# Attention: q and k split by the upper halves of their float32 words, the first rest on POOL, parts in two buffers, k stored three times, V in four banks, early loads

**Profiler page.** How to read it: one execution, slowest core, us unless ns; L and a number is a source line. 1 busy time by engine, 2 the same in 40 slices (tenths; PEclk the granted TensorE clock), 3 DMA queues, 4 the chain that set the end, 5 groups by cost and what they waited for, 6 DMA issues and landing times.

```text
span 2742.8 us, 78483 instructions
## 1 busy us (share of the span) xinstructions
PE 2126.9 (78%) x32776; PEld 1444.1 (53%) x32776; DVE 1608.3 (59%) x2944; ACT 1360.0 (50%) x3028; POOL 696.4 (25%) x852
## 2 busy tenths in 40 slices
PE   1687255999999999974884168566999999994873
PEld 0577222455555555543774167423777777773773
DVE  6300576888888888865003930255777777768103
ACT  1433231777777777763332332142666666663321
POOL 0477300000000000002775157500011001100673
PEclk8799666999999999986997579865999999996897
DMA  3456313011111111102555122322111111101224
GB/s 97 128 170 164 98 52 91 27 32 33 32 33 33 33 33 33 32 21 77 178 169 149 46 50 74 107 67 77 42 43 42 40 42 43 42 29 46 60 82 120
DMA packets 150406, 189.80 MB, mean 69 GB/s; under 512 B 38176, under 2 KB 108736, under 8 KB 149952
## 3 DMA queue, kind: packets, MB, share of 16 engines
q1 hardware_dynamic: 131648, 147.33, 18.0%
q0 software_dynamic: 18432, 37.79, 5.3%
HBM read 133.66 MB, written 46.14 MB: 66 GB/s over the span
## 4 chain that ended last, share of the span: by engine, by line
PE 50%; DVE 22%; POOL 13%; issue 7%; DMA 5%; SPq 2%; ACT 1%; POOLq 0%; DVEq 0%; ACTq 0%
PE ps L790 26%; PE ps L868 12%; DVE rowmax L1315 8%; POOL results L937 7%; POOL work L928 6%; PE ps L707 3%; PE ps L719 3%; DMA work<-tokens_in,token_of 2%; DVE sums L1036 1%; DVE xnT L1159 1%; DVE x L1225 1%; PE ps L811 1%; DMA k_parts<-parts 1%; SPq L379 1%; DVE xn L1236 1%
## 5 line engine op out<-in xcount | busy, mean ns | idle before, releaser
L613 ACT ACTIVATE work<-ps 128x512 f32<-128x512 f32 (+3 forms) x1792 | 900.8, 552 | 421.8 <-PE ps L790 421.0
L1315 DVE TENSOR_REDUCE rowmax<-ps 128x1 f32<-128x1024 f32 (+7 forms) x1024 | 968.1, 986 | 216.2 <-PE ps L790 206.5
L790 PE MATMUL ps<-qs,ks 128*32 128x512 bf16 (+3 forms) x7168 | 665.6, 357 | 0.1
L868 PE MATMUL ps<-work,vr 128*32 128x256 f32 (+1 forms) x7424 | 642.5, 351 | 1.7 <-ACT osb L601 1.2
L790 PE MATMUL ps<-ks,qs 96*32 96x512 bf16 (+3 forms) x7168 | 623.7, 365 | 19.4 <-DMA ks<-k_parts 15.7
L974 POOL TENSOR_TENSOR mp<-mf,nil 8x128 bf16<-8x128 f32 x128 | 57.1, 446 | 1413.9 <-DVE mf L1323 1413.9
L928 POOL DMA_INDIRECT work<-tokens_in,token_of x288 | 280.3, 973 | 418.7 <-DVE token_of L1179 331.8
L790 PE MATMUL ps<-cbf 128*32 128x128 bf16 x4096 | 346.9, 221 | 0.0
L868 PEld LDWEIGHTS ps<-work,vr 128*32 128x32 f32 x7424 | 273.8, 109 | 113.2 <-issue 23.8
L790 PEld LDWEIGHTS ps<-qs,ks 128*32 128x32 bf16 x7168 | 249.7, 96 | 152.0 <-ACT work L613 17.1
L790 PEld LDWEIGHTS ps<-ks,qs 96*32 96x32 bf16 x7168 | 223.5, 96 | 189.8 <-DVE rowmax L1315 86.4
(11 more groups left out here) (172 smaller groups left out, 1660.4 us busy)
## 6 DMA issues: line engine op xcount, KB each, us to landing
wts<-in_experts SPq DMA_DIRECT2D x80, 578.0 KB, 3.9
qs<-q_parts SPq DMA_DIRECT2D x128, 144.0 KB
ks<-k_parts SPq DMA_DIRECT2D x128, 144.0 KB
work<-results SPq DMA_DIRECT2D x64, 256.0 KB, 5.2
k_parts<-parts SPq DMA_DIRECT2D x80, 128.0 KB, 2.4
tokens_in<-xn SPq DMA_DIRECT2D x8, 1024.0 KB, 5.1
wts<-in_experts SPq DMA_DIRECT2D x16, 512.0 KB, 3.8
q_parts<-parts SPq DMA_DIRECT2D x48, 128.0 KB, 2.4
```

What stands on the lines that cost most here:

```text
L613: nc.scalar.activation(ws[:, kt, hf * BLK + lo:(hf + 1) * BLK], ps[:, g % 3, lo:BLK], ACT.Exp, scale=s.scale).then_inc(s.exp_done, 1)
L790: mm = nc.tensor.matmul(ps[own, bank, c0:c1], weights[:, own], moving, start=start, stop=stop, skip_group_check=True)
L868: mm = nc.tensor.matmul(ps[VM * j:VM * (j + 1), 7, c0 * P:QW], vr[:, slot, kt * VW:kt * VW + VM], moving[:, j, c0:, :], start=kt == 0, sto ...
L1315: return v.tensor_reduce(rowmax[:, (r + 2) % RING, q:q + 1], wide, AX.X, ALU.max)
```

**Timings so far.**

| what | value |
| --- | --- |
| median of three runs | 2744.38 us |
| profiled execution, time | 2744.59 us |
| profiled execution, span | 2742.8 us |
| busy PE / DVE / ACT / POOL | 2126.9 / 1608.3 / 1360.0 / 696.4 us |
| granted TensorE clock, mean | 0.882 |
| 372 to 446 us (8 blocks, first attention): PE / DVE / ACT / POOL busy, clock | 39.63 / 54.98 / 20.97 / 0.00 us, 0.75 |
| one block of it on DVE: L1277, L1279, L1284, L1256, L1263, for q and for k | 0.76, 0.76, 0.70, 0.69, 0.70 us |
| one store issued on SP (L379) | 0.60 us |
| V in the first attention (PE L781, its last DVE copy L1308 ends) | 446.24 to 454.33 us |
| V in the second (L781, L1310) | 1877.35 to 1888.69 us |
| first max piece of a head, first / second attention | 461.34 / 1895.87 us |
| 1980 to 2300 us (head loop, second attention): PE / DVE / ACT busy, clock | 313.39 / 231.71 / 202.92 us, 1.00 |

**Task.**

```python
def _L0_attn_ref(x, Wq, bq, Wk, bk, Wv, bv, Wo, bo):
    q = _rope(split(x @ Wq + bq)); k = _rope(split(x @ Wk + bk)); v = split(x @ Wv + bv)
    scores = einsum('bhnd,bhmd->bhnm', q, k) / sqrt(d)
    return merge(softmax(scores) @ v) @ Wo + bo

def _L1_attn_ref(x, W_dq, W_uq, W_dkv, W_uk, W_uv, W_o):
    c_q, c_kv = x @ W_dq, x @ W_dkv                     # to 32 features
    Q, K, V = c_q @ W_uq, c_kv @ W_uk, c_kv @ W_uv      # back to 16 heads of 8
    scores = where(causal, einsum('bqhd,bkhd->bhqk', Q, K) / sqrt(8), -inf)
    return merge(softmax(scores) @ V) @ W_o

x = x + 0.5 * _L0_ffn_ref(_layernorm(x)); x = x + _L0_attn_ref(_layernorm(x)); x = x + 0.5 * _L0_ffn_ref(_layernorm(x))
x = x + 0.5 * _L1_ffn_ref(_layernorm(x)); x = x + _L1_attn_ref(_layernorm(x)); x = x + 0.5 * _L1_ffn_ref(_layernorm(x))
```

**Modification.** In short: part 0 and part 1 are now the upper 16 bits of the float32 words (a bfloat16 view with stride two), not rounded copies, so the first rest no longer waits for ACT's copy; POOL computes it. DVE keeps the q or k itself and part 2. The parts have two buffers (by the block's parity). SP stores q and k three times each (k had five), and a head's k is loaded by three transfers, each repeating one part, where it had one. V uses four PSUM banks. The first four heads' q and k are loaded right behind the last stores, ahead of V. In the first attention PE projects block 0 before the last two groups of transposes. The 8 max pieces are taken in the order of falling size: nothing changes where all have 1024 keys (first attention), and in the causal one the order is reversed, largest first. Only declarations of semaphores are left out of the diff.

```diff
--- before.py
+++ after.py
@@ -56,9 +56,8 @@
 NO_ROOM = float(2 * SLOTS)
 CONST_COLS = 4 * P + 2 * E + TILES[0] + P + 2 * HALVES + 2 * NT
 HOT_CHUNKS = 4
-LOADS = 2
+LOADS = 1 + PARTS
 MAX_PARTS = 2
-STORED = ((0, 1, 2), (0, 1, 2, 0, 1))
 
 
 class Steps:
@@ -97,8 +96,8 @@
 
 
     def __init__(self, keys, turn_after, out_after):
-        self.keys = keys
-        local = [("max", q) for q in range(NKT)]
+        self.keys, self.order = keys, sorted(range(NKT), key=lambda q: -keys[q])
+        local = [("max", q) for q in self.order]
         local.insert(out_after, ("out", 0))
         local.insert(turn_after, ("turn", 0))
         self.local, self.per = local, len(local)
@@ -321,7 +321,7 @@
         bv, bo, wo = sb("bv", [P, D]), sb("bo", [P, D]), [sb(f"wo_{k}", [P, D]) for k in range(2)]
         wd = sb("wd", [P, 2, 32])
         wu = sb("wu", [32, 3, D])
-        parts = sb("parts", [P, 2, PARTS, BLK], BF16)
+        parts = sb("parts", [P, 2, 2, PARTS, BLK], BF16)
         vall = sb("vall", [P, HEADS, NKT, VW])
         qs = sb("qs", [P, RING, N], BF16)
         ks = sb("ks", [P, RING, N], BF16)
@@ -338,7 +338,7 @@
         ps = ctx.enter_context(nc.psum_tensor("ps", [P, 8, BLK], F32))
 
         qp = nc.dram_tensor("q_parts", [HEADS, PARTS * DH, N], BF16).ap()
-        kp = nc.dram_tensor("k_parts", [HEADS, len(STORED[1]) * DH, N], BF16).ap()
+        kp = nc.dram_tensor("k_parts", [HEADS, PARTS * DH, N], BF16).ap()
 
         xd = nc.dram_tensor("tokens_in", [T, D], F32).ap()
 
@@ -367,27 +367,30 @@
             return 4 * ((j + 1) % 2) + w if s.kind == "attn0" else w + j % 2
 
 
+        def upper(k):
+
+            return qk_f[:, k, :].bitcast(BF16).rearrange("p (t two) -> p t two", two=2)[:, :, 1]
+
         def sp_attention(sp, s):
 
-            for j in range(NB):
+            for m in range(2 * NB):
+                j, w = m // 2, m % 2
                 b, c0 = j // 2, (j % 2) * BLK
-                for w, dst in ((0, qp), (1, kp)):
-
-                    sp.wait_ge(s.parts_ready, 2 * j + w + 1)
-                    d = dst[b * H:(b + 1) * H, :, c0:c0 + BLK].rearrange("h (a d) t -> a h d t", d=DH)
-                    for place, a in enumerate(STORED[w]):
-                        sp.dma_start(d[place], parts[:, w, a, :]).then_inc(s.parts_out[w], 16)
-
-            for w in range(2):
-                sp.wait_ge(s.parts_out[w], 16 * NB * len(STORED[w]))
+
+                sp.wait_ge(s.upper_out, 2 * m + 2)
+                sp.wait_ge(s.third_out, m + 1)
+                d = (qp, kp)[w][b * H:(b + 1) * H, :, c0:c0 + BLK].rearrange("h (a d) t -> a h d t", d=DH)
+                for a in range(PARTS):
+                    sp.dma_start(d[a], parts[:, j % 2, w, a, :]).then_inc(s.parts_out[2 * (j % 2) + w], 16)
 
             def load(n, slot):
 
                 q_src = qp[bass.ds(n, 1), :, :].rearrange("o p t -> (o p) t")
-                k_one = kp[bass.ds(n, 1), 0:PARTS * DH, :].rearrange("o p t -> (o p) t")
-                k_src = bass.AP(k_one.tensor, k_one.offset, [[DH * N, PARTS], [N, PARTS * DH], [1, N]])
                 sp.dma_start(qs[0:KQ, slot, :], bcast(q_src, 0, PARTS)).then_inc(s.qk_in[slot], 16)
-                sp.dma_start(ks[0:KQ, slot, :], k_src).then_inc(s.qk_in[slot], 16)
+                for a in range(PARTS):
+                    k_src = kp[bass.ds(n, 1), a * DH:(a + 1) * DH, :].rearrange("o p t -> (o p) t")
+                    sp.dma_start(ks[a * PARTS * DH:(a + 1) * PARTS * DH, slot, :],
+                                 bcast(k_src, 0, PARTS)).then_inc(s.qk_in[slot], 16)
 
             def load_v(n, slot):
                 v_src = vall[:, bass.ds(n, 1), :, :].rearrange("p o k d -> p (o k d)")
@@ -415,10 +418,13 @@
                     load_v(n + RING, r % RING)
 
 
+            for r in range(RING):
+                load(r, r)
             sp.wait_ge(s.v_evac, NB)
             for r in range(RING):
-                load(r, r)
                 load_v(r, r)
+            for w in range(4):
+                sp.wait_ge(s.parts_out[w], 16 * PARTS * NB // 2)
             max_rows(0, 0)
             max_rows(1, 1)
             rounds(step)
@@ -586,13 +592,14 @@
                 if s.kind == "attn1" and j + 1 < NB:
                     compressed(j + 1)
                 for w in range(2):
-                    for a in range(2):
-
-                        act.wait_ge(s.r_ready, 4 * j + 2 * w + a + 1)
-                        if a == 0 and j >= 1:
-
-                            act.wait_ge(s.parts_out[w], 16 * len(STORED[w]) * j)
-                        nc.scalar.copy(parts[:, w, a, :], qk_f[:, 2 + 2 * w + a, :]).then_inc(s.p_copied, 1)
+                    m = 2 * j + w
+                    if j >= 2:
+
+                        act.wait_ge(s.parts_out[2 * (j % 2) + w], 16 * PARTS * (j // 2))
+                    act.wait_ge(s.qk_ready, m + 1)
+                    nc.scalar.copy(parts[:, j % 2, w, 0, :], upper(2 + 2 * w)).then_inc(s.upper_out, 1)
+                    act.wait_ge(s.rest_ready, m + 1)
+                    nc.scalar.copy(parts[:, j % 2, w, 1, :], upper(3 + 2 * w)).then_inc(s.upper_out, 1)
 
             def evacuate(n, slot):
 
@@ -740,17 +747,27 @@
             bodies(engine_loop(pe), s.tiles // s.body, body)
 
         def pe_attention(pe, s):
-            pe_transposes(pe, s, lambda g: None)
             xb = lambda j: xnT[:, j * BLK:(j + 1) * BLK]
+
+            def project_qk(j):
+                for w in range(4):
+                    mm = nc.tensor.matmul(ps[:, qkv_bank(s, j, w), :], wqkv[:, w, :], xb(j), start=True, stop=True)
+                mm.then_inc(s.qkv_done, 1)
+
+            def early(g):
+                if s.kind == "attn0" and g == HB:
+
+                    pe.wait_ge(s.tr_evac, NB * s.k + 1)
+                    project_qk(0)
+
+            pe_transposes(pe, s, early)
             pe.wait_ge(s.tr_evac, NB * (s.k + 1))
             if s.kind == "attn0":
-                for j in range(NB):
+                for j in range(1, NB):
                     if j >= 2:
 
                         pe.wait_ge(s.qkv_free, 2 * (j - 1))
-                    for w in range(4):
-                        mm = nc.tensor.matmul(ps[:, qkv_bank(s, j, w), :], wqkv[:, w, :], xb(j), start=True, stop=True)
-                    mm.then_inc(s.qkv_done, 1)
+                    project_qk(j)
             else:
                 def compress(j):
                     if j >= 1:
@@ -773,12 +790,12 @@
 
             pe.wait_ge(s.qkv_free, 2 * (NB - 1))
             for j in range(NB):
-                if j >= 2:
-                    pe.wait_ge(s.v_evac, j - 1)
+                if j >= 4:
+                    pe.wait_ge(s.v_evac, j - 3)
                 for t in range(TPB):
                     c = (j * TPB + t) * P
                     lhs, rhs = (xnT[:, c:c + P], wqkv[:, 4, :]) if s.kind == "attn0" else (ckv[:, c:c + P], wu[:, 2, :])
-                    mm = nc.tensor.matmul(ps[:, 6 + j % 2, t * P:(t + 1) * P], lhs, rhs, start=True, stop=True)
+                    mm = nc.tensor.matmul(ps[:, 4 + j % 4, t * P:(t + 1) * P], lhs, rhs, start=True, stop=True)
                 mm.then_inc(s.v_done, 1)
             pe.wait_ge(s.v_evac, NB)
             pe.wait_ge(s.qkv_free, 2 * NB)
@@ -793,7 +810,7 @@
 
             def head_max(i, r, bank, q):
                 slot, keys = (r + 2) % RING, s.pieces.keys[q]
-                if q == 0:
+                if q == s.pieces.order[0]:
 
                     pe.wait_ge(s.qk_in[slot], 16 * LOADS * (s.slot0 + i * (ROUND // RING) + (r + 2) // RING + 1))
                 for c in range(0, keys, BLK):
@@ -964,6 +981,15 @@
             v = nc.gpsimd
             st = Steps(pool, s.pool_step)
             link = st.link
+            for m in range(2 * NB):
+                w = m % 2
+                if m >= 2:
+
+                    pool.wait_ge(s.upper_out, 2 * m - 2)
+                    pool.wait_ge(s.third_out, m - 1)
+                pool.wait_ge(s.qk_ready, m + 1)
+                v.tensor_tensor(qk_f[:, 3 + 2 * w, :], qk_f[:, 2 + 2 * w, :], upper(2 + 2 * w),
+                                ALU.subtract).then_inc(s.rest_ready, 1)
 
             def split_max(n, par, slot):
 
@@ -1249,19 +1275,14 @@
                         dve.wait_ge(s.z_scaled, j + 1)
                         link(v.tensor_tensor(x[:, t, :], x[:, t, :], z[:, t, :], ALU.add))
 
-            def first_rest(s, m):
-
-                w = m % 2
-                dve.wait_ge(s.p_copied, 2 * m + 1)
-                v.tensor_tensor(qk_f[:, 3 + 2 * w, :], qk_f[:, 2 + 2 * w, :], parts[:, w, 0, :],
-                                ALU.subtract).then_inc(s.r_ready, 1)
-
             def third_part(s, m):
-                w = m % 2
-                dve.wait_ge(s.r_ready, 2 * m + 2)
-                dve.wait_ge(s.p_copied, 2 * m + 2)
-                v.tensor_tensor(parts[:, w, 2, :], qk_f[:, 3 + 2 * w, :], parts[:, w, 1, :],
-                                ALU.subtract).then_inc(s.parts_ready, 1)
```

(36 more changed lines are left out.)

**Predicted.** Bounds: store landing and ACT's copy in both prologues (9.16, 8.01 us a block), three last reductions in the second head loop (8.84 us a head). Terms 32 + 30 + 16 us, first loop 0: total 78 us, 2667 us, range 2632 to 2700.

**Outcome.** Run time went down by 3.5%.

The changed kernel takes 2647.07 us (2643.21 to 2650.68), beside 2744.72 us for the kernel before: ratio 0.9645, 95% interval 0.9628 to 0.9661, 98 us less. The profiled executions span 2742.8 and 2641.4 us (that of the changed kernel was the shortest of its four, so the two traces lie 101.4 us apart and not 98).

| stretch | before, us | after, us | less |
| --- | --- | --- | --- |
| first attention, up to its first max piece (461.34, 422.07 us) | 461.3 | 422.1 | 39.3 |
| of it: eight blocks, first q operation to V's first copy | 72.8 | 45.9 | 26.9 |
| of it: V's first copy to the first max piece | 15.8 | 8.6 | 7.2 |
| its head loop and both feed-forward stages | 1339.1 | 1336.4 | 2.7 |
| second attention: transposes to first max piece | 95.4 | 68.4 | 27.1 |

The account below looks back on a forecast made before the run.

Parts of the forecast that it names:

- the prologues' landing leaves the chain and DVE is left: Both attentions' prologues: two buffers and three k stores free the chain of the store's landing; 32 us and 30 us less.
- DVE's operations, one after another: First attention's prologue: DVE's 2 x 2.92 us a block, about 6.3 us with waits between dependent operations; eight blocks save 23 us.
- V with the loads: First attention's prologue: early q and k loads save 4 us; four V banks and the early projection about 5.
- two buffers as the cause: First attention's prologue: two buffers and three k stores take the landing off the chain, from 9.16 us a block.
- the loop's term: Second attention's head loop: largest pieces first take 3.10 us of DVE off the chain, PE takes over: 0.25 us a head, 16 us.
- The forecast's rival: Head's start: largest maxima meet widest scores, PE, ACT, DVE wait; 2 us more a head, 128 us, 2810 us; slower: chance 0.03.
- The second attention's blocks: Second attention's prologue: a block from 8.01 to about 5.3 us, held by PE's low clock, ACT's copies or SP; 22 us.

**Why the prediction was right, and where its terms were off.**

**The main cause.** The kernel went from 2744.72 to 2647.07 us, 98 us less. Three stretches gave it, and each lost a wait on its chain: 39.3 us in the first attention's prologue (where the tokens are projected, split into parts and stored), 27.1 us in the second's, 32.4 us from the second's head loop on. The first two come from the chain that a single buffer of parts made: a k store's landing, ACT's copy, DVE's first rest behind that copy, then, as DVE takes its work in program order, the next q's three operations before k's third part, then the stores again, 9.16 us a block. The third comes from the order of the causal max pieces, and it alone, put into the old kernel, took 36 us away (2745.93 to 2710.33 us).

**Right: the prologues' landing leaves the chain and DVE is left.** Said was 32 us for the first attention and 30 for the second; the traces show 39.3 and 27.1. A block of the first went from 9.16 to 5.56 us. With the first rest put back on DVE it took 6.76 us, with two buffers alone in the old kernel 7.24 us: at each step the block is what DVE has to do (3.38 and 3.62 us for q or k), so DVE binds it. In the second attention DVE isn't alone, as said below.

**Off: DVE's operations, one after another.** For a block of the first attention the forecast put 6.3 us where 5.56 were measured. It added up the durations of the operations (5.84 us) and 0.5 us of waits. In the trace an operation of 0.69 us is followed after 0.60 us by the next, where the next doesn't need its result. The first q operation came 5.2 us earlier and V with the loads took 7.2 us less, where 9 us had been forecast for the two. The 5.2 us aren't all the early projection's: that operation began at 372.8 us as the mean of three traces without it and at 368.7 us of five with it. The four V banks and the early loads were in every run of the changed kernel, so neither has a measured price of its own.

**Half right: two buffers as the cause.** The prediction named two buffers and three k stores. With one buffer the changed kernel took 2649.24 us, ratio 0.9654 beside 0.9645: no difference that the times can show. In the old kernel the second buffer alone saved 32 us (ratio 0.9885), about a third of the whole gain. Both hold, since the change cuts the same chain twice. In the changed kernel's first attention POOL makes the rest from the float32 words, ACT's copy feeds nothing but the store, and ACT stood 1.6 to 1.7 us before each first copy waiting for a landing without lengthening the block. There either cut suffices to take the landing away: the eight blocks took 45.8 us with one buffer and 45.9 with two. In the second attention each cut alone gives most of it but not all: of 64.9 us the buffer alone left 47.1, everything but the buffer 49.3, with DVE's third part waiting up to 1.29 us for landings, and both together 45.0. In the first the gain from 7.24 to 5.56 us a block comes from the second cut, of which taking the rest from DVE is 1.20. How much the two k stores less give when there is one buffer wasn't tried: they save 1.2 to 1.3 us of issue on that chain (0.60 us each and the gap).

**Wrong: the loop's term, 16 us where 32.4 were measured, and the reason for it.** The prediction said that the turn, which moves a head's maxima to the other axis, waits for the three largest reductions, and that PE, busy 313 of 320 us, would take over at once, so 0.25 us a head. A head went from 8.83 to 8.25 us, 0.58 less. Two steps failed, the size (that PE has no room and takes over at once) and the reason (that the wait is the turn's). The total of 78 us fell 20 short of the 98, 16 of them by this term, and a range of 2632 to 2700 us had room for it.

- The size failed because a busy share of PE was read as its load. PE was busy 245 of 250 us before and 250 of 250 after, while 6493 and 6933 matmuls ran in them. PE's weight loads were busy 182.8 and 197.8 us: they had room, and rose by 8%. The Trainium skill, Perfetto Trace Analysis, "Identifying the Most-Contended Engine", says that the busy share of matmuls isn't a good measure of how close a kernel is to the roofline, because pipelined instructions of PE look smaller in the trace, and to take the weight loads' share (or the share of peak operations) in its place; in these two stretches the weight loads' share did show the room, and the matmuls' didn't.
- The reason failed too. With the old order of the pieces and the turn two pieces later, a head took 8.91 us and the kernel 2683.21 us, ratio 0.9773, beside 0.9756 with the turn in its place. The same 3.10 us of three reductions stood in the chain, now in front of a max piece. What waits is the ring of two bank pairs: whatever comes two pieces after a large one waits for its reduction (0.96, 1.08 and 1.21 us for 768, 896 and 1024 keys). In the kernel before, weight loads stood still for a reduction once a head in front of the turn and twice in front of max pieces, 0.78 us together; in the changed kernel none did.
- Why the order matters is read from the traces and not tested by itself. In ascending order the three largest reductions meet the head's end, where the causal scores are narrowest and PE has least else to do: in those 3.10 us its weight loads were busy 1.89 us (61%), in the other 5.73 us of the head 4.55 us (79%). In descending order the large reductions run beside the widest scores, and the chain in the loop is PE alone. A third bank pair in the ring, with the old order, would test it; no run has one.

**The forecast's rival**, that largest maxima and widest scores at a head's start would make PE, ACT and DVE wait for each other and cost 2 us a head, didn't come: in 250 us of the loop DVE and ACT were busy 196 and 173 us, and neither is in the chain.

**The second attention's blocks**, forecast at 5.3 us, took 5.6 (45.0 us in eight). Their chain of waits has two things in it: PE's projections at the lower clock, as forecast, and POOL's rest with DVE's third part beside it. The first weighs more: with the rest back on DVE the eight blocks still took 44.4 us. Both are below.

**What to carry to other kernels.**

When a chain through several engines is cut in two places, each cut alone can show most of the gain of removing the wait, or all of it; undo one part from the new kernel and add one part to the old one before you say what it was worth, and look at each stage, since here the two attentions gave different answers. Size what a freed engine can do from its weight loads or its instructions per time, not from a matmul busy share near 100%. In a short ring of buffers with pieces of unequal size, try their order: here the large ones beside the large other work of PE took 0.58 us from a head of 8.83, while moving the one instruction that was seen to wait moved the wait.

**What the runs showed of the hardware.**

**POOL and DVE hold each other up.** In the second attention's prologue of the changed kernel POOL's subtraction and DVE's third part (both read two operands from SBUF) start together. The timeline of both:

```profile
1799.98 1.04 POOL L991 TENSOR_TENSOR work<-work 128x512 f32<-128x512 f32 x1 [5.17 <-DVE work L1312]
1800.03 1.54 DVE L1284 TENSOR_TENSOR parts<-work 128x512 bf16<-128x512 f32 x1 [0.21 <-DVE work L1312]
1801.49 0.68 DVE L1312 COPY work<-ps 128x512 f32<-128x512 f32 x1
```

POOL ends at 1801.02, and DVE's operation at 1801.57: by these records 0.99 us of waiting and 0.55 of work, where it took 0.69 alone. From one third part to the next DVE took 2.36 us so (1786.75 to 1789.11), and 2.11 us with the rest among its own operations (1798.51 to 1800.62 in that run). So the exchange gains nothing there: with the rest on DVE the eight blocks took 44.4 us, with POOL 45.0, at a mean granted clock of 0.72 and 0.68. The Trainium skill, SBUF — State Buffer, "SBUF: two separate sides", has this as an exclusive lock on a shared pair of ports that a DVE operation with two SBUF inputs and a POOL operation that reads SBUF take for a whole instruction; these spans agree. In the first attention the two start apart (third part at 386.19, POOL at 386.44 us), POOL's takes 1.33 us (1.04 at 369.94, with no third part beside it), 0.43 of them while the third part still runs, and DVE loses nothing: its next two operations, with an operand in PSUM, take their usual 0.74 and 0.75 us.

**The granted clock didn't follow PE's busy share.** Stretches of the changed kernel (busy us of PE, of PE's weight loads, DVE, ACT, POOL; clock, DMA share, GB/s); the first two lie in the second attention's blocks, the last in the first's:

```profile
1775.00:1800.00 25.00, 21.44 (x35) 5.32 (x35) 16.28 (x17) 14.24 (x27) 9.00 (x9) 0.75 0.52 142
1800.00:1817.00 17.00, 16.73 (x44) 9.62 (x42) 13.45 (x13) 9.25 (x15) 6.21 (x6) 0.50 0.43 117
...
368.00:412.00 44.00, 29.90 (x92) 13.98 (x90) 42.57 (x63) 20.23 (x33) 20.31 (x16) 1.00 0.46 124
```

PE had 1.00 (2.4 GHz) while busy 68% of the time, and 0.50 (1.2 GHz) while busy 98% of it, right behind a stretch of 86%. Two things stand against a simple reading. At the lower level the same work takes about twice as long, so those 98% are work for about half the time at the higher one. And the matmuls differ: those at 0.50 have weights of 32 columns or 32 rows, those at 1.00 are 128 by 128. The clock was 1.00 from 1785 to 1790 us; then PE was idle for 2.21 us, and four matmuls that had taken 1.90 us took 3.62. At the lower level a block's projections took 3.55 + 2.00 + 1.72 = 7.27 us in the chain, at the higher one some 3.8 (1.83 + 1.05 + 0.87). It was 0.50 from 1795 to 1827 us, and why it stayed there is open.
